# A graph layer's output stage: one addition moved to VectorE, the layer norm applied by ScalarE, eight buffers for x and y

### Which function is being tuned?

```python
def _layernorm(x, axis=-1, eps=1e-05):
    m = jnp.mean(x, axis=axis, keepdims=True)
    v = jnp.var(x, axis=axis, keepdims=True)
    return (x - m) / jnp.sqrt(v + eps)
def _batchnorm(x, g, b):
    mu = jnp.mean(x, axis=0)
    var = jnp.mean((x - mu) ** 2, axis=0)
    return (x - mu) * jax.lax.rsqrt(var + EPS) * g + b
...
    return _batchnorm(conv_out + h_attn + h, norm2_g, norm2_b)   # y before its batch norm
...
# the third layer, per head h
Wx = x @ Ws[h] + Wb[h]
s = Wx[v_tgt] @ a_w[h, :d] + Wx[v_src] @ a_w[h, d:] + a_b[h]
```

### What was edited?

GpSimd's addition of y and x becomes VectorE's. VectorE's `norm.scale` is replaced by a 128 x 1 product on VectorE (`norm.scale_on_act`) and a 128 x 512 activation on ScalarE (`norm.finish_on_act`). x, y and their semaphores get eight slots, the norm's small tiles four, and the loops are unrolled by eight. The functions on VectorE and ScalarE stand in a new order.

```diff
--- before.py
+++ after.py
@@ -1847,19 +1847,19 @@
         scale, shift, tmp = st.sb("scale", [P, KC]), st.sb("shift", [P, KC]), st.sb("tmp", [P, KC])
         diag = st.sb("diag", [P, 2, KC, P])
         scale_row, shift_row = st.sb("scale_row", [P, D]), st.sb("shift_row", [P, D])
-        xt, yt = st.slots(st.sb, "xt", 4, [P, D]), st.slots(st.sb, "yt", 4, [P, D])
+        xt, yt = st.slots(st.sb, "xt", 8, [P, D]), st.slots(st.sb, "yt", 8, [P, D])
         res, xT = st.slots(st.sb, "res", 2, [P, D]), Halves(st, "xT", [P, KC, P], 1)
         xf, xf_made = st.slots(st.sb, "xf", 2, [P, KC, P]), st.sem("xf_made")
         out, out_uv = st.sb("out", [P, D]), st.slots(st.sb, "out_uv", 2, [P, 2 * HEADS])
         p_row, p_out = st.slots(st.ps, "p_row", 2), st.ps("p_out")
         p_turn, p_uv = st.slots(st.ps, "p_turn", 2), st.slots(st.ps, "p_uv", 2)
         weights, moments, step, prep, spread = (st.sem(n) for n in ("weights", "moments", "step", "prep", "spread"))
-        x_in, y_in = st.slots(st.sem, "x_in", 4), st.slots(st.sem, "y_in", 4)
+        x_in, y_in = st.slots(st.sem, "x_in", 8), st.slots(st.sem, "y_in", 8)
         x_stored, uv_stored, out_stored = (st.slots(st.sem, "x_stored", 2), st.slots(st.sem, "uv_stored", 2),
                                            st.sem("out_stored"))
         scaled, shifted, summed, turned, product, out_made, uv_product, uv_made = (
             st.sem(n) for n in ("scaled", "shifted", "summed", "turned", "product", "out_made", "uv_product", "uv_made"))
-        norm = LayerNorm(nc, st, c, "norm")
+        norm = LayerNorm(nc, st, c, "norm", 4)
 
         with nc.Block() as block:
             @block.sync
@@ -1870,9 +1870,9 @@
                     .then_inc(weights, 16)
 
                 def load(t, s):
-                    wait(sp, summed, t - 3)
+                    wait(sp, summed, t - 7)
                     sp.dma_start(xt[s][:, :], rows(x1, t)).then_inc(x_in[s], 16)
-                    wait(sp, norm.made, t - 3)
+                    wait(sp, norm.made, t - 7)
                     sp.dma_start(yt[s][:, :], rows(y, t)).then_inc(y_in[s], 16)
 
                 def store_x(t, s):
@@ -1884,11 +1884,11 @@
                     sp.dma_start(rows(uv, t), out_uv[s % 2][:, :]).then_inc(uv_stored[s % 2], 16)
 
                 def store_out(t, s):
-                    if s == 0:
+                    if s % 4 == 0:
                         wait(sp, out_made, t + 4)
                         sp.dma_start(rows(wx, t), out[:, :]).then_inc(out_stored, 16)
 
-                over_tiles(sp, NT, 4, (0, load), (4, store_x), (6, store_uv), (7, store_out))
+                over_tiles(sp, NT, 8, (0, load), (4, store_x), (6, store_uv), (7, store_out))
                 for stored in (x_stored, uv_stored):
                     for s in range(2):
                         sp.wait_ge(stored[s], 16 * len(range(s, NT, 2)))
@@ -1899,15 +1899,10 @@
                 pool.wait_ge(prep, 3)
 
                 def shift(t, s):
-                    wait(pool, x_in[s], landed(t, s, 4))
+                    wait(pool, x_in[s], landed(t, s, 8))
                     nc.gpsimd.tensor_tensor(xt[s][:, :], xt[s][:, :], shift_row[:, :], ALU.add).then_inc(shifted, 1)
 
-                def add(t, s):
-                    wait(pool, scaled, t + 1)
-                    wait(pool, shifted, t + 1)
-                    nc.gpsimd.tensor_tensor(yt[s][:, :], yt[s][:, :], xt[s][:, :], ALU.add).then_inc(summed, 1)
-
-                over_tiles(pool, NT, 4, (0, shift), (1, add))
+                over_tiles(pool, NT, 8, (0, shift))
 
             @block.vector
             def _(dve):
@@ -1933,23 +1928,23 @@
                 dve.wait_ge(prep, 3)
 
                 def rest(t, s):
-                    if s == 0:
+                    if s % 4 == 0:
                         wait(dve, xT.hi_made, t + 4)
                         wait(dve, product, t)
                         rest_of_blocks(nc, xT.lo[0][:, :, :], p_turn[0], xT.hi[0][:, :, :]).then_inc(xT.made, 4)
 
                 def scale_y(t, s):
-                    wait(dve, y_in[s], landed(t, s, 4))
+                    wait(dve, y_in[s], landed(t, s, 8))
                     nc.vector.tensor_tensor(yt[s][:, :], yt[s][:, :], scale_row[:, :], ALU.mult).then_inc(scaled, 1)
+
+                def add(t, s):
+                    wait(dve, scaled, t + 1)
+                    wait(dve, shifted, t + 1)
+                    nc.vector.tensor_tensor(yt[s][:, :], yt[s][:, :], xt[s][:, :], ALU.add).then_inc(summed, 1)
 
                 def norm_sums(t, s):
                     wait(dve, summed, t + 1)
-                    norm.sums(dve, yt[s][:, :], t, s % 2)
-
-                def norm_scale(t, s):
-                    wait(dve, turned, t - 1)
-                    wait(dve, x_stored[s % 2], landed(t, s % 2, 2) - 16)
-                    norm.scale(dve, res[s % 2][:, :], yt[s][:, :], t, s % 2)
+                    norm.sums(dve, yt[s][:, :], t, s % 4)
 
                 def evacuate_uv(t, s):
                     wait(dve, uv_product, t + 1)
@@ -1958,13 +1953,13 @@
                         .then_inc(uv_made, 1)
 
                 def evacuate(t, s):
-                    if s == 0:
+                    if s % 4 == 0:
                         wait(dve, product, t + 4)
                         wait(dve, out_stored, 4 * t)
                         nc.vector.tensor_tensor(out[:, :], p_out[:, :], bias[:, :], ALU.add).then_inc(out_made, 4)
 
-                over_tiles(dve, NT, 4, (1, norm_sums), (0, scale_y), (2, norm_scale), (4, evacuate_uv), (5, evacuate),
-                           (3, rest))
+                over_tiles(dve, NT, 8, (1, add), (0, scale_y), (4, evacuate_uv), (1, norm_sums), (5, evacuate),
+                           (2, lambda t, s: norm.scale_on_act(dve, t, s % 4)), (3, rest))
 
             @block.scalar
             def _(act):
@@ -1973,16 +1968,21 @@
                 act.wait_ge(step, 1)
                 nc.scalar.activation(tmp[:, :], tmp[:, :], ACT.Exp, scale=-0.5).then_inc(step, 1)
 
+                def norm_scale(t, s):
+                    wait(act, turned, t - 1)
+                    wait(act, x_stored[s % 2], landed(t, s % 2, 2) - 16)
+                    norm.finish_on_act(act, res[s % 2][:, :], yt[s][:, :], t, s % 4)
+
                 def copy_turned(t, s):
                     wait(act, turned, t + 1)
                     wait(act, uv_product, t - 1)
                     nc.scalar.copy(xf[s % 2][:, :, :], p_turn[s % 2][:, :].rearrange("p (k m) -> p k m", k=KC))\
                         .then_inc(xf_made, 1)
-                    if s == 0:
+                    if s % 4 == 0:
                         wait(act, product, t)
                         copy_blocks(nc, xT.hi[0][:, :, :], p_turn[0]).then_inc(xT.hi_made, 4)
 
-                over_tiles(act, NT, 4, (1, lambda t, s: norm.root(act, t, s % 2)), (3, copy_turned))
+                over_tiles(act, NT, 8, (3, copy_turned), (1, lambda t, s: norm.root(act, t, s % 4)), (2, norm_scale))
 
             @block.tensor
             def _(pe):
@@ -1997,7 +1997,7 @@
                 def turn(t, s):
                     wait(pe, norm.made, t + 1)
                     wait(pe, xf_made, t - 1)
-                    if s == 2:
+                    if s % 4 == 2:
                         wait(pe, xT.made, t + 2)
                     turn_blocks(nc, c, p_turn[s % 2], res[s % 2]).then_inc(turned, 1)
 
@@ -2010,12 +2010,12 @@
                     ins.then_inc(uv_product, 1)
 
                 def multiply(t, s):
-                    if s == 0:
+                    if s % 4 == 0:
                         wait(pe, xT.made, t + 4)
                         wait(pe, out_made, t)
                         multiply_halves(nc, p_out[:, :], xT, 0, range(KC), w_halves, range(KC)).then_inc(product, 4)
 
-                over_tiles(pe, NT, 4, (3, turn), (4, multiply_uv), (4, multiply))
+                over_tiles(pe, NT, 8, (3, turn), (4, multiply_uv), (4, multiply))
 
 
 class TurnedWeights:
```

### What did one profiled run look like?

One profiled execution on the slowest core, in us unless ns is written; L12 is line 12 of the kernel. 1 busy time (PEld: TensorE's weight loads), 2 busy tenths in 40 slices (PEclk: granted clock), 3 DMA queues, 4 the chain that ended last, 5 costly groups with the idle time before them and its releaser, 6 DMA issues. The chain is left out here.

```text
span 3867.4 us, 61950 instructions
## 1 busy us (share of the span) xinstructions
PE 3342.1 (86%) x15228; PEld 2503.0 (65%) x15228; DVE 2606.6 (67%) x5789; ACT 1348.5 (35%) x3065; POOL 2115.8 (55%) x2380
## 2 busy tenths in 40 slices
PE   6999999939999799999677997677796769985998
PEld 4888888826666577777424886666585237751776
DVE  5333333339999599999814998677444668853898
ACT  0111111118999466666433111222112212221222
POOL 1111111156666499998744774777675657755332
PEclk9999999969999899999888998666798989998999
DMA  3333333355555344444386775677453879978898
GB/s 114 118 115 116 117 116 116 115 163 152 164 161 152 117 144 145 145 142 144 126 276 229 219 217 172 195 220 218 132 169 90 295 270 308 310 274 308 279 299 263
DMA packets 400003, 717.73 MB, mean 186 GB/s; under 512 B 101230, under 2 KB 103837, under 8 KB 399774
## 3 DMA queue, kind: packets, MB, share of 16 engines
q1 hardware_dynamic: 333610, 524.76, 41.8%
q0 software_dynamic: 66288, 191.78, 16.4%
HBM read 421.49 MB, written 294.76 MB: 185 GB/s over the span
## 5 line engine op out<-in xcount | busy, mean ns | idle before, releaser
L445 DVE TENSOR_TENSOR sort_res<-sort_p_out,sort_bias 128x512 f32<-128x512 f32 x158 | 109.3, 692 | 391.4 <-PE sort_p_out L242 391.4
L242 PE MATMUL sort_p_out<-sort_w_lo,sort_xT_hi 128*128 128x512 f32 x948 | 371.6, 392 | 0.0
L242 PE MATMUL sort_p_out<-sort_w_hi,sort_xT_hi 128*128 128x512 f32 x948 | 371.2, 392 | 0.0
L548 POOL CAST sort_pos_i<-sort_rank 125x1 int32 (+1 forms) x80 | 16.9, 212 | 571.6 <-DVE sort_rank L434 514.8
L242 PE MATMUL sort_p_out<-sort_w_hi,sort_xT_lo 128*128 128x512 f32 x948 | 271.7, 408 | 0.0
L242 PEld LDWEIGHTS sort_p_out<-sort_w_lo,sort_xT_hi 128*128 128x128 f32 x948 | 178.6, 188 | 40.6
L242 PEld LDWEIGHTS sort_p_out<-sort_w_hi,sort_xT_hi 128*128 128x128 f32 x948 | 178.5, 188 | 39.9
L520 ACT COPY sort_res<-sort_p_out 128x512 f32<-128x512 f32 x79 | 46.5, 588 | 416.3 <-PE sort_p_out L242 416.3
L242 PEld LDWEIGHTS sort_p_out<-sort_w_hi,sort_xT_lo 128*128 128x128 f32 x948 | 166.5, 189 | 26.4
L927 DVE COPY sums_res<-sums_p_sum 128x512 f32<-128x512 f32 x158 | 108.1, 690 | 89.1 <-DMA sums<-sums_res 66.9
L1908 POOL TENSOR_TENSOR heads_yt<-heads_yt,heads_xt 128x512 f32<-128x512 f32 x79 | 118.1, 1496 | 57.2 <-DVE heads_yt L1943 57.2
(11 more groups left out here) (468 smaller groups left out, 10800.7 us busy)
## 6 DMA issues: line engine op xcount, KB each, us to landing
sums<-sums_res SPq DMA_DIRECT2D x237, 256.0 KB, 4.5
from_src<-sort_res SPq DMA_DIRECT2D x79, 256.0 KB, 2.0
from_dst<-sort_res SPq DMA_DIRECT2D x79, 256.0 KB, 2.6
from_x<-sort_res SPq DMA_DIRECT2D x79, 256.0 KB, 2.0
sums<-messages_res SPq DMA_DIRECT2D x79, 256.0 KB, 2.1
update_fx<-from_x SPq DMA_DIRECT2D x79, 256.0 KB, 2.6
x<-update_res SPq DMA_DIRECT2D x79, 256.0 KB, 4.0
conv_xt<-x SPq DMA_DIRECT2D x79, 256.0 KB, 2.9
```

The costliest lines, as they stand in the source:

```text
L242: ins = nc.tensor.matmul(out, x_half[:, i, :], w_half[:, j, :], start=n == 0, stop=n == len(products) - 1)
L445: nc.vector.tensor_tensor(res[n][s % 2][:, :], p_out[n][:, :], bias[n][:, :], ALU.add)\
```

### What were the times without the change?

| | before |
|---|---|
| time, median of 3 runs | 3880.26 us (3872.67 to 3881.78) |
| the profiled execution's own time | 3869.06 us |
| its span in the profile | 3867.4 us |
| mean granted TensorE clock | 0.926 |
| busy: PE, DVE, ACT, POOL | 86%, 67%, 35%, 55% of the span |
| heads stage, first DMA issue | 2399.6 us from the start |
| busy in 2500 to 2600 us: PE, DVE, ACT, POOL | 76.9, 72.1, 28.8, 70.3 us of 100 |
| granted clock and DMA share there | 0.68, 0.75 |

### What happened to the run time?

Change in run time: +2.7%.

| | before | after |
|---|---|---|
| time, median | 3881.02 us (3872.67 to 3886.36, 4 runs) | 3984.14 us (3977.41 to 3989.67, 4 runs) |
| ratio to before | 1 | 1.0267 (95% interval 1.0242 to 1.0292) |
| the profiled execution's own time, its span | 3869.06, 3867.4 us | 3986.23, 3984.5 us |
| last store of scores issued | 2737.95 us | 2845.80 us |
| a tile in 2440 to 2720 us (280 us over loads of x) | 3.94 us | 280 / 53 = 5.28 us |

The kernel became slower by 103 us. The heads stage began 1.8 us later (2402.4 us) and issued its last store of scores 108 us later; 79 x (5.28 - 3.94) = 106 us, so the loss is a longer step in every tile.

The account below looks back on a forecast made before the run. VectorE's own work was to bound the heads stage: 79 x (3.94 - 3.35) = 47 us less, a few taken back by the longer prologue and tail, so 3880 - 45 = 3835 us, within 3812 to 3866.

Parts of the forecast that it names:

- The loop is gone and VectorE's own work becomes the limit: Heads stage: with both products on VectorE, its own work bounds a tile at 3.35 us instead of 3.94.
- 3.35 us a tile: Heads stage, VectorE: 0.66 + 0.66 addition and scaling, 0.87 sums, 0.7 rest, about 2.9 us, plus 0.45 collisions.
- The old loop: Heads stage before: GpSimd's addition 1.50 us, VectorE's sums 0.69 and 0.18, scaling 1.10; 3.47 us plus about 0.4 hand-overs.
- ScalarE has room for the norm: Heads stage: ScalarE was said to have room for the norm moved from VectorE; no size given.
- TensorE is about as near: Heads stage: TensorE called about as near a bound as the DMA queue's 3.0 us a tile; no own size.
- Collisions were put at 0.45 us a tile: Heads stage: VectorE's collisions with GpSimd's shift add 0.45 us a tile, the mean of 1.10 over 0.66.
- The DMA queue is the next bound, at 3.0 us a tile: Heads stage loads: 76.1% of 3.94 us is 3.0 us, near enough to hold tiles back now and then.
- 3.94 us is set by the loop between GpSimd and VectorE: Heads stage before: each engine waits for the other, GpSimd 57.2 us and VectorE 55.6 us, setting 3.94 us a tile.
- Eight buffers keep loads ahead: Heads stage: eight buffers were said to keep loads of x ahead; no size given.
- strongest way to the other side: Heads stage: both VectorE operations wait out a GpSimd addition, 0.9 us each; about 4.2 us a tile, kernel 3900 us.

### Why was the prediction wrong?

The prediction was 3835 us, 45 us less than before; measured were 103 us more. Each ratio below is to the kernel before run beside it: 3881.02 us beside the changed kernel, 3871.92 us beside the two kernels with a shortened product, 3870.63 us beside the others.

**The main cause is an order, and the prediction did not look at it.** The change also moved VectorE's evacuation of the scores (0.17 us; it takes TensorE's finished scores out of their result buffer) from behind the norm's sums to ahead of them. The scores of tile t - 4 come from TensorE, where they stand behind the transpose of tile t - 3, which waits for ScalarE's norm of t - 3, and that stands behind a root which needs the sums of the step before. So each tile went once round three engines, 5.28 us instead of 3.94. With the evacuation put back behind the sums, and the addition, the norm on ScalarE and the eight buffers all kept, the kernel (the mended kernel below) took 3881.4 us (1.0026 of before) instead of 1.0267. With the scores product put ahead of the next transpose on TensorE instead, it took 3878.85 us (1.002). And the kernel before, with nothing of the change but the evacuation put first, took 3964.3 us (1.0236).

The Trainium skill, page "TensorE: Matmul & The Clock Gate", section "Architectural detail: the array is 16× 32×32, not 1× 128×128", says that the queues of ACT and DVE are strict FIFO. The trace agrees: VectorE idled 2.56 us ahead of the evacuation that began at 2560.47 us, although the addition that the sums behind it need had ended by 2557.31 us, and the sums began 0.10 us after the evacuation did.

**"The loop is gone and VectorE's own work becomes the limit", at 3.35 us a tile: the step that failed.** The old loop did go; the sums' wait of 55.6 us for GpSimd's addition fell to 0. But VectorE was busy 60% of the time, not full: it idled 167.1 us ahead of the evacuation of the scores, and a tile took 5.28 us. The prediction summed VectorE's durations and never followed its list of functions in order, asking of each what it stands behind.

**"ScalarE has room for the norm": true, and beside the point.** ScalarE was busy 37 us in 100. Its norm (0.81 us) lay in the circle, though. With the norm alone back on VectorE the kernel took 3941.48 us (1.0191): about 0.37 us a tile, or 29 us of the loss, came from that leg.

**"TensorE is about as near": named and not priced.** Even with the circle open the gain of 45 us did not come; the mended kernel took 11 us more than the one before beside it. The product of every fourth tile holds TensorE for 5.0 us at a stretch, and such a step takes 5.0 to 6.2 us where the others take 2.3 to 4.6. An average of TensorE's load does not show that. With that product cut to one matmul of twelve the mended kernel took 3833.16 us (0.9894) and the kernel before, cut alike, 3861.17 us (0.9962). So with neither the circle nor the product in the way, the change is worth 28 us of the 45 foretold.

**"3.35 us a tile": close to a measured 3.39 us, by luck.** That is a tile of the mended kernel with the short product. But VectorE, which the prediction had full at 3.35 us, was busy 170.7 of 200 us there, 2.89 us a tile with its collisions, and stood 0.4 us a tile waiting for TensorE's scores. Collisions were put at 0.45 us a tile on the two large operations:

```profile
L1943 DVE TENSOR_TENSOR heads_yt<-heads_yt,heads_xt 128x512 f32<-128x512 f32 x59 | 40.6, 687 | 1.1 <-issue 0.4
...
L1938 DVE TENSOR_TENSOR heads_yt<-heads_yt,heads_scale_row 128x512 f32<-128x512 f32 x59 | 40.3, 683 | 0.0
...
L1045 DVE SCALAR_TENSOR_TENSOR heads_norm_shift<-heads_norm_moments,heads_norm_inv 128x1 f32<-128x1 f32 x59 | 26.1, 442 | 0.0
```

Here (2440 to 2640 us) those two took their undisturbed 0.69 and 0.68 us, and what was lost, 0.30 us a tile, the 128 x 1 shift lost (0.44 instead of 0.14 us). In the changed kernel itself the addition took 0.99 and the scaling 0.86 us on average, 0.49 us over together.

**"The DMA queue is the next bound, at 3.0 us a tile": it was not reached, and was put too high.** The queue's share was 49.4% of 5.28 us in the changed kernel and 76.2% of 3.39 us in the mended one with the short product, 2.6 us a tile both times.

**"3.94 us is set by the loop between GpSimd and VectorE": mostly right.** With the short product the kernel before still took 3.77 us a tile, the two engines waited for each other in nearly every tile, and VectorE no longer waited for TensorE. The product made up the rest.

**"Eight buffers keep loads ahead": no run shows that they mattered.** The kernels with either order mended have them and are within 0.3% of the one before (1.0026 and 1.002). Eight buffers alone were not run; with four, VectorE's scaling did not wait for y either (0.0 us).

The prediction's strongest way to the other side, two collisions of 0.9 us in each tile and 3900 us, did not happen either: the addition was 0.31 us over on average and the scaling 0.18.

### What carries over to other kernels?

In a software pipeline whose engines work through ordered lists, a small operation that waits for another engine must not stand ahead of the work that feeds that engine. Follow each list round until it comes back to its start, and count how many tiles lie between: one tile per turn makes the whole turn the price of a tile. Where every engine is less busy after a change, look for such a circle before counting durations. A burst on one engine every fourth tile is a limit of its own, which shares of busy time hide.

### What did the runs show of the hardware?

The granted clock was 0.50 (1.2 GHz) in 2440 to 2640 us of the two kernels in which the large product was cut from twelve matmuls to one, with TensorE busy 163.2 of 200 us in the mended one; with the full product, and TensorE busy 155.6 us, the mended kernel was granted 0.70 there. So leaving out matmuls lowered the clock of those that were left. Within one kernel both levels occur: in the changed one four transposes and eight scores matmuls took 1.11 and 1.73 us at 2562.79 us, in a stretch granted 0.50, and 0.60 and 0.96 us after the large product at 2569.87 us. In the circle that leg counts in full: the turn from 2560.47 us, at the low level, took 5.09 us, and the one from 2571.31 us, with 0.66 and 0.96 us on TensorE, took 4.31 us. That is still more than the 3.94 us a tile of before, so the low clock lengthens a turn but is not what closes the circle. In 2440 to 2720 us the kernel before was granted 0.67 and the changed one 0.63; the clock's share of the 103 us was not measured apart.

VectorE operations with two SBUF inputs waited out a GpSimd operation that had begun before them. These three rows are of the changed kernel:

```profile
2561.68 1.26 POOL L1903 TENSOR_TENSOR heads_xt<-heads_xt,heads_shift_row 128x512 f32<-128x512 f32 x1 [2.11 <-DMA heads_xt<-x]
...
2562.18 1.32 DVE L1943 TENSOR_TENSOR heads_yt<-heads_yt,heads_xt 128x512 f32<-128x512 f32 x1
...
2563.42 0.68 DVE L1938 TENSOR_TENSOR heads_yt<-heads_yt,heads_scale_row 128x512 f32<-128x512 f32 x1
```

GpSimd ended at 2562.94 us and the addition 0.56 us later, about its own undisturbed length. Where VectorE was first it was the other way round: an addition that began at 2566.63 us took its 0.69 us, and GpSimd's operation, begun 0.01 us behind it, took 1.82 us instead of 1.26. The Trainium skill, page "SBUF — State Buffer", section "SBUF: two separate sides", describes the port pair that the two engines share as an exclusive lock, held for a whole instruction by whichever starts first, and names VectorE operations with two SBUF inputs among those that take it. The trace agrees, by these lengths. The sums, which read one tile, took 0.68 us at 2571.40 us beside a GpSimd operation of 1.26 us, neither of them longer than alone. Even the 128 x 1 shift on VectorE took between 0.14 and 1.27 us in the changed kernel.
